# Graph attention with 20 of 64 probability tiles transposed by VectorE in 32 by 32 blocks

### What does this kernel compute?

```python
q, k, v = heads(x @ Wq), heads(x @ Wk), heads(x @ Wv)      # b, h, n, 32
scores = einsum('bhnd,bhmd->bhnm', q, k) / sqrt(32)
scores = where(adj[:, None], scores, -inf)
attn = softmax(scores)
out = einsum('bhnm,bhmd->bhnd', attn, v)                   # heads put side by side again
out = layernorm(x + relu(out) @ Wo)                        # x: (16, 512, 256), f32
```

### What does the change do?

In the first two groups (steps 0 to 31) all odd steps, and in the third (steps 32 to 47) the odd steps of the first two node tiles, are not transposed by TensorE. VectorE transposes their 32x32 blocks from SBUF to SBUF (in the place of its copy), and 16 transfers per group then move the blocks to their partitions (`move_blocks`). Even steps go on as before, but except in the last group their columns are written in block order. Reciprocals are widened to 512 columns by GpSimd (`widen`) and transposed by TensorE in four matmuls. The high and low split of the second graph's q and k goes from ScalarE and VectorE (`high_qk`, `low_qk`) to a ScalarE copy and two GpSimd passes. The first four steps are the four heads of the first node tile, each from its own 32 partitions. `qk_parts` has one buffer, and the positions of the projections, of `attend` and of the small passes move.

```diff
+    BLOCKED = (4, 4, 2, 0)
+    def blocked(n):
+        return n % 2 == 1 and n % GS // HG < BLOCKED[n // GS]
+    COPIES_A = [n for n in TURNED if n % 2 == 0 or n == B * STEPS - 1]
+    COPIES_V = [n for n in TURNED if n not in COPIES_A]
-        qk_parts = sb("qk_parts", [P, NG, 4, N], F32R)
+        qk_parts = sb("qk_parts", [P, 4, N], F32R)
-        probs_t = [sb(f"probs_t{g}", [P, HG, NT, N]) for g in range(NG)]
+        even_t = [sb(f"even_t{g}", [P, HG // 2, NT, N]) for g in range(NG)]
+        odd_t = sb("odd_t", [P, HG // 2, NT, N])
+        blocks = [sb(f"blocks{n}", [P, HG // 2, NT, N]) for n in range(2)]
 # sync
+            def move_blocks(n):
+                wide_to = BLOCKED[n] * DK
+                sp.wait_ge(s_blocked, upto(BY_BLOCKS, GS * (n + 1) - 1))
+                if n == 1:
+                    sp.wait_ge(s_av, n)
+                if n == 2:
+                    sp.wait_ge(s_moved, n * MOVED)
+                for shift in range(HG):
+                    for a in range(HG):
+                        c = (a + shift) % HG
+                        of = blocks[n % 2][:].rearrange("p h m (c k) -> p h m c k", c=HG)
+                        sp.dma_start(odd_of(n)[c * DK:(c + 1) * DK, :, :, a * P:a * P + wide_to],
+                                     of[a * DK:(a + 1) * DK, :, :, c, :wide_to]).then_inc(s_moved, 16)
-            stack(0, 0, range(1, HG))
             sp.wait_ge(s_xlo, DT)
             load_x(1, 0)
             load_x(1, 1)
+            stack(0, 0)
             stack(0, 1)
-            sp.dma_start(x_res[:], x_d[0]).then_inc(s_xres, 16)
             sp.wait_ge(s_mask0, NT)
             sp.dma_start(adj_in[:], adj_d[1]).then_inc(s_adj1, 16)
             stack(1, 0)
+            move_blocks(0)
+            sp.wait_ge(s_xlo, 2 * DT)
+            sp.dma_start(x_res, x_d[0]).then_inc(s_xres, 16)
             stack(1, 1)
+            move_blocks(1)
+            move_blocks(2)
 # tensor
+            def first_scores():
+                for n, (qp, kp) in enumerate(((HIGH[0], HIGH[1]), (LOW[0], HIGH[1]), (HIGH[0], LOW[1]))):
+                    ...
+                    for h in range(HG):
+                        rows = slice(h * DK, (h + 1) * DK)
+                        last = pe.matmul(bank(h), qk_parts[rows, qp, cols(0)], qk_parts[rows, kp, :],
+                                         start=(n == 0), stop=(n == 2))
             def turn(b, s):
+                n = STEPS * b + s
+                if n not in TURNED:
+                    return
             ...
-            def spread_rden(b, g):
-                pe.wait_ge(s_recip, 2 * b + g + 1)
-                dst = spread_bank(b, g)
+            def spread_rden(n):
+                pe.wait_ge(s_wide, n + 1)
                 for t in range(NT):
-                    for h in range(HG):
-                        s = t * HG + h
-                        last = pe.matmul(dst[h * DK:(h + 1) * DK, cols(t)],
-                                         rden[:, g, s:s + 1].broadcast_to([P, DK]), ident[:],
-                                         start=True, stop=True)
+                    last = pe.transpose(work_ps[:, 0, cols(t)], wide[:, cols(t)], ident[:])
                 last.then_inc(s_spread, 1)
-            def attend(b, g, ms):
+            def attend(n, ms):
+                b, g = n // NG, n % NG
+                if ms[0] == 0:
+                    pe.wait_ge(s_copied_a, upto(COPIES_A, GS * (n + 1) - 1))
+                    ...
+                    pe.wait_ge(s_moved, MOVED * (n + 1))
                     ...
 # attend stood behind steps 22 and 24 of graph 0, and 3 and 5, 19 and 23 of graph 1; now:
+                        if s == 24:
+                            pe.wait_ge(s_qkcopy, 3)
+                            spread_rden(0)
+                        if s == 26:
+                            attend(0, (0,))
                         ...                      # (1,), (2,), (3,) behind steps 27, 28, 29
 # graph 1
+                        if s == 7:
+                            pe.wait_ge(s_vc, 3)
+                            spread_rden(1)
+                        if s == 11:
+                            attend(1, (0,))
                         ...                      # 12, 13, 14
+                        if s == 22:
+                            attend(2, (0,))
                         ...                      # 23, 24 (with spread_rden(2)), 25
 # vector
+            def turn_blocks(b, s):
+                ...
+                if n == 2 * GS + 1:
+                    dve.wait_ge(s_moved, MOVED)
+                dve.wait_ge(s_exped, n + 1)
+                to = blocks[NG * b % 2 + g][:, h // 2].rearrange("p m (c t i) -> p t (m c) i", c=HG, t=NT)
+                dve.transpose(to[:, t], probs[:, s % SLOTS, :].rearrange("p (k i) -> p k i", i=DK)
+                              ).then_inc(s_blocked, 1)
             def copy_turned(b, s):
+                if blocked(n):
+                    turn_blocks(b, s)
+                    return
+                ...
+                if n == COPIES_V[0]:
+                    dve.wait_ge(s_moved, 2 * MOVED)
                 ...
 # gpsimd
+            def split_qk(g, which):
+                ...
+                pool.wait_ge(s_qkcopy, n + 1)
+                start_met(pool.tensor_copy(qk_parts[:, HIGH[which], :], qk_copy[which])).then_inc(s_qkhi1, 1)
+                pool.wait_ge(s_qkhi1, n + 1)
+                pool.tensor_tensor(qk_parts[:, LOW[which], :], qk_copy[which],
+                                   qk_parts[:, HIGH[which], :].bitcast(F32), ALU.subtract).then_inc(s_qklo1, 1)
+            def widen(n):
+                ...
+                pool.wait_ge(s_recip, n + 1)
+                start_met(pool.tensor_copy(wide.rearrange("p (s k) -> p s k", k=DK),
+                                           rden[:, g, :].unsqueeze(2).broadcast_to([P, GS, DK]))
+                          ).then_inc(s_wide, 1)
```

More of the change, by code:

```diff
@@ L57, in build, with upto @@
     out_d = out.rearrange("b (t p) d -> b p t d", p=P)
+    def blocked(n):
+        return n % 2 == 1 and n % GS // HG < BLOCKED[n // GS]
+    BY_BLOCKS = [n for n in range(B * STEPS) if blocked(n)]
+    TURNED = [n for n in range(B * STEPS) if not blocked(n)]
+    COPIES_A = [n for n in TURNED if n % 2 == 0 or n == B * STEPS - 1]
+    COPIES_V = [n for n in TURNED if n not in COPIES_A]
+    def upto(steps, n):
+        return sum(k <= n for k in steps)
     with ExitStack() as ctx:
@@ L100, in build @@
         rstd = [sb(f"rstd{b}", [P, NT]) for b in range(B)]
+        qk_copy = [w_in[:, i].rearrange("p c d -> p (c d)") for i in range(2)]
+        wide = w_in[:, 2].rearrange("p c d -> p (c d)")
         out_sb = w_in[:, 0:2].rearrange("p w c d -> p (w c) d")
@@ L146, in build @@
         s_qklo = sem("s_qklo")
+        s_qkcopy = sem("s_qkcopy")
+        s_qkhi1 = sem("s_qkhi1")
+        s_qklo1 = sem("s_qklo1")
         s_v = sem("s_v")
@@ L184, in place, with bank, parts_of, odd_of @@
         def place(b, s):
-            if b == 0 and s < GS:
-                return 0, s % NT, s // NT
             return s // GS, s % GS // HG, s % HG
-        def bank(b, s):
-            return (STEPS * b + s) % BANKS
+        def bank(n):
+            return tr_ps[:, 1, :] if n == HG - 1 else sc_ps[:, n % BANKS, :]
+        def parts_of(n):
+            if n == 1:
+                return blocks[1][:].rearrange("p h m n -> p (h m) n")[:, 0:4].bitcast(F32R)
+            return qk_parts[:]
+        def odd_of(n):
+            return blocks[1] if n == 2 else odd_t
+        def turned_of(n, h):
+            return (odd_of(n) if h % 2 else even_t[n % NG])[:, h // 2]
         def nodes(p):
@@ L230, in load_adj0, with stack @@
                 sp.dma_start(adj_in[:, t, :], adj_d[0, :, t]).then_inc(s_adj0[t], 16)
-            def stack(b, g, heads=range(HG)):
-                sp.wait_ge(s_qklo, 4 * b + 2 * g + 2)
-                if b:
+            def stack(b, g):
+                if b == 0:
+                    sp.wait_ge(s_qklo, 2 * g + 2)
+                else:
+                    sp.wait_ge(s_qklo1, 2 * g + 2)
                     sp.wait_ge(s_scored, GS * (g + 1))
                 pairs = (slice(1, 3), slice(1, 4, 2), slice(0, 3, 2))
-                for h in heads:
+                for h in range(HG):
                     for r, parts in enumerate(pairs):
                         sp.dma_start(stacks[r * DK:(r + 1) * DK, :, HG * g + h, :].bitcast(F32),
-                                     qk_parts[h * DK:(h + 1) * DK, g, parts, :].bitcast(F32)
+                                     parts_of(NG * b + g)[h * DK:(h + 1) * DK, parts, :].bitcast(F32)
                                      ).then_inc(s_stack[g][h], 16)
+            def move_blocks(n):
+                wide_to = BLOCKED[n] * DK
+                sp.wait_ge(s_blocked, upto(BY_BLOCKS, GS * (n + 1) - 1))
+                if n == 1:
+                    sp.wait_ge(s_av, n)
[7 more added lines that the diff above has]
```

(192 more changed lines are left out.)

306 lines of the change are left out of this document (135 added, 171 removed).

### What does the profiler show before the change?

One profiled execution on the slowest core, in us unless ns is written; L12 is line 12 of the kernel. 1 busy time (PEld: TensorE's weight loads), 2 busy tenths in 40 slices (PEclk: granted clock), 3 DMA queues, 4 the chain that ended last, 5 costly groups with the idle time before them and its releaser, 6 DMA issues.

```text
span 108.6 us, 2350 instructions; the slowest of 8 cores (106.1 to 108.6 us)
## 1 busy us (share of the span) xinstructions
PE 97.7 (90%) x803; PEld 71.6 (66%) x803; DVE 82.7 (76%) x221; ACT 74.4 (69%) x182; POOL 30.4 (28%) x35
## 2 busy tenths in 40 slices
PE   5959999999999997699999999999999999999800
PEld 2316567899888885454999554799965747789500
DVE  1417696999899999238999953999999979667460
ACT  4210368799899999636799966799995957674000
POOL 2002160049600000496158000600000004995220
PEclk9999985999999999999999999999999999999998
DMA  3779568844964799960066930000000500000622
GB/s 74 176 213 308 196 154 208 115 165 109 208 162 100 133 342 252 240 183 14 0 145 151 211 79 0 0 9 0 0 0 0 173 29 0 0 6 17 176 97 97
DMA packets 9082, 12.33 MB, mean 114 GB/s; under 512 B 1072, under 2 KB 4656, under 8 KB 9072
## 3 DMA queue, kind: packets, MB, share of 16 engines
q1 hardware_dynamic: 8928, 12.06, 43.7%
q10 hardware_dynamic: 144, 0.13, 0.4%
HBM read 5.24 MB, written 1.05 MB: 58 GB/s over the span
## 4 chain that ended last, share of the span: by engine, by line
PE 61%; DVE 21%; issue 7%; DMA 5%; SPq 1%; POOLq 1%; POOL 1%; DVEq 1%; ACT 0%
PE tr_ps L315 18%; DVE probs L739 10%; PE sc_ps L306 9%; PE av_ps L368 8%; DVE probs_t L754 6%; DMA w_in<-in_L_gnn_Wk 5%; PE work_ps L346 5%; PE sc_ps L300 3%; PE work_ps L359 3%; PE work_ps L418 3%; PE av_ps L395 2%; DVE qk_parts L764 2%; PE work_ps L332 1%; PE work_ps L334 1%; PE work_ps L336 1%
## 5 line engine op out<-in xcount | busy, mean ns | idle before, releaser
L629 ACT ACTIVATE probs<-probs,row_min 128x512 f32<-128x512 f32 x64 | 46.1, 724 | 8.2 <-DVE row_min L739 8.2
L739 DVE CUSTOM_DVE_ANT_0 probs<-sc_ps,mask 128x512 f32<-128x512 f32 x64 | 43.2, 686 | 9.0 <-PE sc_ps L306 6.8
L315 PE MATMUL tr_ps<-ident,probs 128*128 128x128 f32 x256 | 39.2, 275 | 0.7 <-DVE probs_t L754 0.4
L315 PEld LDWEIGHTS tr_ps<-ident,probs 128*128 128x128 f32 x256 | 31.4, 142 | 7.9 <-DVE probs_t L754 2.1
L306 PE MATMUL sc_ps<-stacks 96*128 96x512 f32 x60 | 27.4, 456 | 0.0
L639 ACT COPY probs_t<-tr_ps 128x512 f32<-128x512 f32 x33 | 19.0, 576 | 5.7 <-PE tr_ps L315 5.2
L754 DVE COPY probs_t<-tr_ps 128x512 f32<-128x512 f32 x31 | 21.3, 686 | 0.3 <-PE tr_ps L315 0.3
L306 PEld LDWEIGHTS sc_ps<-stacks 96*128 96x128 f32 x60 | 11.5, 191 | 5.9 <-issue 4.6
L969 POOL TENSOR_SCALAR mask<-adj_in 128x512 bf16<-128x512 int32 x4 | 7.7, 1926 | 20.6 <-DMA adj_in<-in_adj 15.8
L629 ACT ACTIVATION_READ_ACCUMULATOR probs<-probs,row_min 128x1 f32 x64 | 12.3, 192 | 0.0
L368 PE MATMUL av_ps<-probs_t,v_sb 128*32 128x512 f32 x96 | 11.5, 595 | 0.0
(11 more groups left out here) (114 smaller groups left out, 129.6 us busy)
## 6 DMA issues: line engine op xcount, KB each, us to landing
stacks<-qk_parts SPq DMA_DIRECT2D x45, 128.0 KB, 2.7
xt_in<-in_x_t SPq DMA_DIRECT2D x4, 256.0 KB, 4.4
adj_in<-in_adj SPq DMA_DIRECT2D x4, 256.0 KB, 7.4
x_res<-in_x SPq DMA_DIRECT2D x2, 512.0 KB, 6.2
adj_in<-in_adj SPq DMA_DIRECT2D x1, 1024.0 KB, 11.3
out<-w_in SPq DMA_DIRECT2D x1, 512.0 KB, 3.9
out<-adj_in SPq DMA_DIRECT2D x3, 128.0 KB, 1.8
w_in<-in_L_gnn_Wq SPq DMA_DIRECT2D x2, 128.0 KB, 4.4
```

What stands on the lines that cost most here:

```text
L315: last = pe.transpose(tr_ps[:, s % 2, cols(m)], probs[:, s % SLOTS, cols(m)], ident[:])
L629: act.activation(probs[:, s % SLOTS, :], probs[:, s % SLOTS, :], ACT.Exp, bias=row_min[:, s:s + 1], scale=-1.0, accum_out=den[:, g, HG * t ...
L739: start_met(dve.tensor_tensor_reduce(probs[:, s % SLOTS, :], sc_ps[:, bank(b, s), :], mask[:, t, :], 1.0, 3.0e38, ALU.add, ALU.min, row_mi ...
```

### How fast was the old version?

| | |
|---|---|
| time, median of 3 runs | 111.59 us (110.75 to 112.96) |
| profiled execution, span first to last instruction | 108.6 us (its own time is not on the page) |
| span of the 8 cores | 106.1 to 108.6 us |
| busy: TensorE, VectorE, ScalarE, GpSimd | 97.7, 82.7, 74.4, 30.4 us |
| mean granted TensorE clock, per core | 0.977 to 0.992 |
| DMA packets, bytes | 9082, 12.33 MB |
| chain of waits: TensorE, VectorE | 61%, 21% of the span |

### Faster or slower?

Run time went up by 20.2%.

| | before | changed |
|---|---|---|
| time, median | 111.89 us (110.75 to 112.96) | 134.48 us (133.01 to 135.27) |
| ratio, 95% interval | | 1.2017 (1.1929 to 1.2105) |
| span of the 8 cores, profiled execution | 106.1 to 108.6 us | 126.6 to 133.5 us |
| busy: TensorE, VectorE, ScalarE, GpSimd | 97.7, 82.7, 74.4, 30.4 us | 98.2, 79.2, 73.9, 39.4 us |
| DMA packets, bytes | 9082, 12.33 MB | 22379, 17.96 MB |

What follows compares the result with a forecast made beforehand. It took VectorE to bound the kernel from 27 to 44 us and TensorE after, with VectorE the next limit. From 111.6 us, less 8.7 us gain, plus 3.2 us stall, it forecast 106.1 us, range 101.5 to 114.5.

Steps and rivals of the forecast that it cites:

- the stall of each set: Waits for each of three sets of 16 transfers on the stacks' queue: 1 to 1.5 us each, 3.2 us in all.
- the 10.4 us from the last block to the attend: First set: time between its last turned block (step 18) and its attend (step 26), at about 1.3 us a step.
- The 8.7 us gain: Gain before stalls: 6.5 us after 44 us, 1.2 us in the VectorE stretch, 1 us ahead of it.
- VectorE's idle time: After 44 us, about 4.4 and 3.4 us idle; expected to limit the gain there, counted as 6.5 us.
- TensorE's saving: Four transposes fewer in 20 of 64 steps and cheaper reciprocal spreads: 10.6 us less TensorE work.
- the start was to give 1 us: Ahead of the VectorE stretch, the first four steps become 12 matmuls with heads side by side: 1 us gained.
- the 0.58 us that the prediction had from the chain: VectorE's block-transpose pass out of SBUF, priced as a copy of the same 128x512 holds the chain: 0.58 us.
- The strongest way to slower: Transfers in 256 short runs, not 64: some 18 us a set, 116 us total; slower by over 2% had chance 0.25.

### Why was the prediction wrong?

**The main cause.** The change took 22.6 us more (134.48 for 111.89 us), and 16 to 17 us of that are its 48 moves, transfers that it put on the one queue that also issues the 48 stacks and the loads, at 0.65 us each from start to start. With the moves alone left out the kernel took 117.23 us. With all 48 issued, but an eighth of the runs (pieces of 512 bytes) in each, it took 131.76 us: 48 small transfers, with their waits, alone bring back 14.5 us. With the same bytes in 4 issues a set, not 16, it took 125.12 us, 7.9 us above the kernel without moves. So the number of issues is the larger part, and bytes and runs the smaller; the two overlap. The other 5.3 us came from the late places of the TensorE work, told below. The moves were not tried on a second queue.

**The step that failed first: the stall of each set, put at 1 to 1.5 us, 3.2 us in all.** The prediction priced a set alone, 12 us from first issue to landing, against the 10.4 us from the last block to the attend. It named the stacks ahead of the second set and gave them no time in the sum, and those ahead of the first set it did not name. Per group of 16 steps the queue has 12 stacks and 16 moves: 12 x 0.63 + 16 x 0.65 = 18 us of issuing, beside loads and waits, where 16 steps last some 21 us. The first set's blocks were ready at 36.8 us, the queue came to them at 44.0 us, they landed at 57.6 us: 21 us in place of 12. The 10.4 us came out: TensorE stood from 47.2 us, for 10.6 us, in order, with score tiles for only three steps ahead, so VectorE and ScalarE stood as well. The second set made VectorE wait 5.2 us. The queue stayed late, since the next stacks wait for scores, and those for the moves. In the chain of waits its issuing is 39%, where it was 1% before. With the first set issued ahead of the stacks TensorE did not wait for it, but the kernel took 137.00 us: the stacks were late instead.

**The clock was not in the sum.** Behind the stand, eight attend matmuls took 1.94 us at a granted clock of 0.50 and 1.00 us at full clock, and in the 5 us after it TensorE was busy throughout at the low clock. Over the span TensorE was busy 98.2 us with 639 matmuls, and 97.7 us with 803 before: the work that the missing transposes save does not show in the busy time, which fits the low clock. How much of the kernel's time that is was not tested.

**The 8.7 us gain did not come either.** With the moves left out the kernel was still 5.3 us above before. Three things were wrong in it. First, the gain was measured on VectorE's idle time alone, as if VectorE set the pace before 44 us and would be the next limit after. In the kernel before, ScalarE was the fuller one from 27 to 44 us (16.43 of 17 us, VectorE 16.11), and with the moves left out it was busy 21.00 of 21 us from 26 to 47 us. What that costs is not settled: with half of each of 16 ScalarE copies left out as well, the time was 115.80 us, and its interval overlaps that of 117.23 us.

Second, the prediction took TensorE's saving as good wherever it fell, and new places as free. The transposes were taken from steps 1 to 39; to give the moves time, attends and the output product were put up to 9 steps later, most of them into the steps that save nothing. From 69 to 95 us TensorE was busy 24.79 of 26 us, and ScalarE did 16.77 us of work there for 21.66 before. With that work put back near its old places, and no moves, the kernel took 110.78 us, 6.4 us less; part of this may be the clock, which was 0.81 from 47 to 56 us with the late places and 1.00 with the old ones.

Third, the start was to give 1 us and lost time. The first four score tiles were done side by side in 1.2 us, where 12 matmuls in a row took 3.3 us before, but steps 4 to 7 now need the stacks of all four heads, issued from 12.75 to 20.4 us. In the changed kernel TensorE did 8.39 of 13 us of work from 12 to 25 us, where it was full before. Without moves and late places 8.4 steps were done by 26 us, 10.1 before (means of eight cores). This was read from the traces and not isolated.

What was right: one block transpose took VectorE 0.706 us where a copy took 0.686 us, though both stand above the 0.58 us that the prediction had from the chain, and the spread of the reciprocals took 0.44 for 1.08 us. The middle did get faster: without moves and late places 36.8 steps were done from 26 to 69 us for 32.4 before. But after 69 us three steps fewer were done in 26 us, why is open, and in sum the change without its moves and its late places is worth 1.2% (interval 0.2% to 2.1%), not 8%.

**The other side.** The strongest way to slower named the runs of each transfer, 18 us a set and 116 us. The direction was there, with bytes and runs as its reason. They are the lesser part; the count was the larger, and the size was missed by 18 us.

### What carries over to other kernels?

Before work goes to transfers, add up the issues of the whole queue per stage, start to start, with what already stands on it, and compare that with the length of the stage; then the bytes, which here kept the DMA engines busy as well. Twelve large transfers beat 48 small ones here, by 9.4 us. An engine's saving counts only in the stretch where that engine sets the pace, and the new limit is the fullest of all other engines there, ScalarE too, not the one that is named. Work put off to hide a latency is not free: look at how full the engine is where it lands.

### What did the runs show of the hardware?

An issue cost the queue the same for 16 KB as for 128 KB: 0.591 us (median) in 32 runs, 0.606 us in 256 runs. With 512 KB in 1024 runs it was 0.822 us, and up to 3.8 us. Landing went from 1.8 to 3.2 to 5.8 us. The Trainium skill ("DMA: Bandwidth & Descriptors", "Anatomy of one DMA — SWDGE (gpsimd) path") puts a fixed part of about 2.0 us on a transfer issued by GpSimd; these were issued by another engine, and the small ones landed in 1.8 us. The same page of the Trainium skill ("Issuing engines are not separate DMA queues") says that the time to initiate a transfer "is usually small relative to the DMA itself". Here it was a third of the small moves' landing time, and the queue's issuing was 39% of the changed kernel's chain of waits.
